# One kernel, one block: the first layer's projection, attention and routing written out as a single order of work on one Trainium2 core

## The chip, the cores and the metric

One core of one Trainium2 chip runs the whole kernel in a single launch. The metric is device time in microseconds (us). Engines: PE multiplies matrices into PSUM (the accumulator memory, 8 banks of 512 f32 columns for each partition), DVE (VectorE) and ACT (ScalarE) read PSUM and write SBUF, POOL (GpSimd) works in SBUF and issues indirect DMAs, SP issues the other DMAs. Each engine executes its own instruction stream in order and waits on semaphores.

## What is computed

Two layers of attention and a mixture of experts, each followed by x = layernorm(x + f(x)), over B, S, D = 4, 1024, 256. Only the first layer's attention and the choice of experts are touched:

```python
def _L0_attn_ref(x, WQ, WK, WV, WO):          # 16 heads of 16
    Q, K, V = (proj(WQ), proj(WK), proj(WV))
    scores = jnp.einsum('bhqk,bhsk->bhqs', Q, K) / jnp.sqrt(dk)
    scores = jnp.where(mask, scores, -jnp.inf)    # causal
    attn = jax.nn.softmax(scores, axis=-1)
    out = jnp.einsum('bhqs,bhsk->bhqk', attn, V)
    return jnp.einsum('bsf,df->bsd', out, WO)
def _L0_ffn_ref(x, gate_w, gate_b, w1, b1, w2, b2):   # E, K, C = 64, 3, 128
    logits = xf @ gate_w + gate_b
    top_l, top_i = jax.lax.top_k(logits, K)
    gates = jax.nn.softmax(top_l, axis=-1)
    pos = (jnp.cumsum(oh, axis=0) * oh).sum(-1) - 1
    buf = jnp.zeros((E, C, D), x.dtype).at[fe, pos].set(xf[tok], mode='drop')
```

## The kernel before

The 4096 tokens are eight units of 512. The first layer runs as four blocks, one after the other, with everything passed on through HBM.

**project** (L143 on): for each unit it transposes x, multiplies by WQ and WK (four tiles r of 128x512) and by WV, and splits each q and k value into three bf16 parts: the high part (ACT), the remainder (DVE), the middle part (ACT), the low part (POOL). Parts and values go to HBM.

**attend** (L313 on): 16 steps s, one for each batch and group of four heads. Of a step, pass 1 finds the row maxima of the scores: 38 tiles ("p1", PE into ps_1, DVE reduces them, L509, L512 and L632). Pass 2 recomputes the transposed scores with the maxima taken off ("s2", L521), ACT takes exp (L597), POOL masks the diagonal blocks (L622), PE multiplies by the values ("av", L536); a step has 12 such blocks n, the first four for its first half j = 0. The sums are copied out of ps_o (ACT for j = 0, L603; DVE for j = 1, L650), turned ("heads", L544), divided by DVE (L656) and stored in HBM. The maxima are turned ("max", L553) and put by two small DMAs into two rows of the operand (L447). Pass 1 of step s+1 is interleaved with pass 2 of step s by a plan that spreads DVE's columns over PE's work. PSUM: ps_1 has two banks, ps_2 four, ps_o one, ps_t one. PE's loop has three steps in its body and turns five times; the other engines' loops turn after each step (SP's after three). SP loads the operands of step s+3 (19 DMAs) when step s is over, and writes fill pieces of 1 MB between steps.

**route** (L802 on): for each unit it loads the heads' outputs and x, turns and multiplies by WO, adds x, takes layernorm (square root on ACT, L755), makes the logits, chooses three experts and their slots on DVE (L1069 to L1141), and scatters the rows by 12 indirect DMAs on POOL (L1023). It may start only when attend is over.

**experts** (L1145 on) then runs the 64 experts. Two experts' weights are loaded during route.

Of the kernel before, what the change touches and what calls it, by code (L numbers as in the profile page):

```python
# [83 lines left out]
def constants(nc, ctx):  # L84
# [8 lines left out]
        "own": st.sb("own", [FG, P]),  # L93
# [4 lines left out]
    with ExitStack() as tmp:  # L98
# [5 lines left out]
        def _(pool):  # L104
# [7 lines left out]
            d.did(pool.memset(c["own"][:], 1.0))  # L112
# [6 lines left out]
            for name in ("ident", "identb"):  # L119
# [8 lines left out]
            d.did(pool.affine_select(out=c["own"][:], in_=c["own"][:], compare_op=ALU.is_ge, fill=0.0,  # L128
                                     base=0, pattern=[[-DK, HG], [0, STRIP]], channel_multiplier=1))
            d.wait()  # L130
            d.did(pool.affine_select(out=c["own"][:], in_=c["own"][:], compare_op=ALU.is_ge, fill=0.0,
                                     base=DK - 1, pattern=[[DK, HG], [0, STRIP]], channel_multiplier=-1))
            d.wait()
# [9 lines left out]
def project(nc, c, w, ins, x_dram, dram):  # L143


    NT = CH // P
    PER = S // CH
    NSTORE = 6 + G
    with ExitStack() as ctx:
        st = Stage(nc, ctx, "p")  # L150
        xin = [st.sb(f"xin{p}", [P, NT, D]) for p in range(PER)]
        xT = st.sb("xT", [P, DT, CH])
        rest = [st.sb(f"rest{r}", [P, CH]) for r in range(4)]
        parts = [[st.sb(f"part{p}_{k}", [P, 4, CH], BF16) for k in range(3)] for p in range(PER)]
        vpad = [st.sb(f"vpad{p}", [P, NT, G, P]) for p in range(PER)]
        ps_x = st.ps("ps_x", [P, DT, CH])
        ps_qk = st.ps("ps_qk", [P, 4, CH])
        ps_v = st.ps("ps_v", [P, 2, 2, D])
        w_in = [st.sem(f"{k}_in") for k in w]
        x_loaded = [st.sem(f"x_loaded{p}") for p in range(PER)]  # L160
        stored = [st.sem(f"stored{p}") for p in range(PER)]
        xT_psum, xT_a, xT_v = st.sem("xT_psum"), st.sem("xT_a"), st.sem("xT_v")
        qk_psum, v_psum, v_ready = st.sem("qk_psum"), st.sem("v_psum"), st.sem("v_ready")
        hi_ready, rest_ready = st.sem("hi_ready"), st.sem("rest_ready")
        mid_ready, low_ready, pads = st.sem("mid_ready"), st.sem("low_ready"), st.sem("pads")
        block = ctx.enter_context(nc.Block())

        @block.sync
        def _(sp):

            for p in range(PER):
# [139 lines left out]
def attend(nc, c, dram):  # L311

    N = B * G
    NBUF = 3
# [2157 lines left out]
```

## Time and profile before

| | |
|---|---|
| Median of 3 runs | 2248.59 us (2240.16 to 2253.67) |
| Profiled execution, its own time | 2235.4 us |
| Its span (first to last instruction) | 2232.9 us |
| Mean granted TensorE clock | 0.896 |
| PE / DVE / ACT / POOL busy | 1799.6 / 990.4 / 818.2 / 487.4 us |

The span is what the trace covers; the time has 2.5 us around it. Times in the trace count from the span's start. The median of the runs is 13.2 us (0.6%) above the profiled execution. A busy PE is not a PE at its peak, since the ends of matmuls are modelled.

### The profile page before, as it was taken

Reading aid. Unit: us, or ns where it says so; the run is one execution under the profiler, and the core shown is the slowest. Engines: PE = TensorE matmul, PEld = TensorE weight load, DVE = VectorE, ACT = ScalarE, POOL = GpSimd, SP = SyncE. Lnnn points to the kernel's source line nnn. Section 1 sums busy time; section 2 is a strip of 40 time slices with the busy share of each in tenths; the row PEclk is TensorE's granted clock in tenths of the full one; section 3 lists DMA queues with packets and bytes.
Section 4 is the critical chain, followed back from the end, with each engine's and each line's share of the span. In section 5 each row is a group of like instructions: output and inputs, shape, how many; then the busy total and the mean of one; then the engine's idle time right before and its main releaser. Section 6 shows DMA issues by size and latency. Waiting matters only on the chain. (4 is left out here: it accounts for less than half of the span.)

```text
span 2232.9 us, 40084 instructions
## 1 busy us (share of the span) xinstructions
PE 1799.6 (81%) x13152; PEld 1300.3 (58%) x13152; DVE 990.4 (44%) x2697; ACT 818.2 (37%) x1717; POOL 487.4 (22%) x583
## 2 busy tenths in 40 slices
PE   6949988999997555499999999268888854999980
PEld 4513333333332444499999998146656654999970
DVE  3337877878774487111110110357766441111117
ACT  3404555555555221133333332134434321333322
POOL 3321111111111166200000000634554222111110
PEclk9958999999999676699999999589999976999995
DMA  5892655665731652499999996553433305224006
GB/s 162 256 149 41 142 106 130 133 111 114 160 50 30 186 171 67 158 340 346 342 342 346 343 345 221 172 86 75 103 83 59 47 22 175 87 85 136 17 16 222
DMA packets 312258, 344.71 MB, mean 154 GB/s; under 512 B 57796, under 2 KB 276091, under 8 KB 311488
## 3 DMA queue, kind: packets, MB, share of 16 engines
q1 hardware_dynamic: 297920, 316.81, 50.7%
q0 software_dynamic: 14208, 26.06, 4.2%
q8 instruction: 93, 1.52, 0.3%
q14 instruction: 37, 0.30, 0.0%
HBM read 252.36 MB, written 94.80 MB: 155 GB/s over the span
## 5 line engine op out<-in xcount | busy, mean ns | idle before, releaser
L597 ACT ACTIVATE a_prob<-a_ps 128x1024 f32<-128x1024 f32 (+3 forms) x384 | 301.7, 810 | 289.9 <-PE a_ps L521 287.2
L632 DVE TENSOR_REDUCE a_mpart<-a_ps 128x1 f32<-128x512 f32 (+3 forms) x432 | 271.3, 666 | 47.8 <-PE a_ps L512 28.2
L509 PE MATMUL a_ps<-a_kop,a_qop 96*128 96x512 bf16 (+3 forms) x768 | 249.7, 347 | 48.8 <-DMA a_val<-s_values 28.7
L1297 ACT ACTIVATE e_hT<-e_ps_h,ew_b 128x128 f32<-128x128 f32 x512 | 146.3, 369 | 308.2 <-PE e_ps_h L1273 308.2
L509 PEld LDWEIGHTS a_ps<-a_kop,a_qop 96*128 96x128 bf16 x768 | 76.4, 100 | 256.6 <-DVE a_mpart L632 150.9
L1894 POOL DMA_INDIRECT m_ans<-s_answers,k_gidx x96 | 91.7, 955 | 516.2 <-POOLq L2435 482.9
L521 PE MATMUL a_ps<-a_qop,a_kop 98*128 98x512 bf16 (+3 forms) x768 | 186.8, 332 | 16.5 <-issue 13.2
L622 POOL TENSOR_SCALAR_AFFINE_SELECT a_prob<-a_prob 128x512 f32<-128x512 f32 x128 | 81.6, 637 | 494.3 <-ACT a_prob L597 494.3
L536 PE MATMUL a_ps_o<-a_prob,a_val 128*32 128x512 f32 (+3 forms) x1536 | 163.3, 505 | 0.6 <-POOL a_prob L622 0.3
L2284 ACT ACTIVATE f_hT<-f_ps_h,ew_b 128x128 f32<-128x128 f32 x320 | 91.4, 369 | 189.3 <-PE f_ps_h L2266 189.3
L632 DVE TENSOR_REDUCE a_mlow<-a_ps 128x1 f32<-128x384 f32 (+3 forms) x176 | 107.8, 640 | 79.9 <-PE a_ps L512 74.0
L1273 PE MATMUL e_ps_h<-e_xT,ew_w 128*128 128x128 f32 x1024 | 121.2, 277 | 0.0
L1273 PE MATMUL e_ps_h<-e_xT,e_w 128*128 128x128 f32 x1024 | 119.6, 275 | 0.0
L1273 PEld LDWEIGHTS e_ps_h<-e_xT,ew_w 128*128 128x128 f32 x1024 | 118.6, 194 | 0.0
L1023 POOL DMA_INDIRECT s_slots<-r_y,r_sidx x96 | 94.5, 984 | 104.6 <-DVE r_sidx L1122 77.8
L1273 PEld LDWEIGHTS e_ps_h<-e_xT,e_w 128*128 128x128 f32 x1024 | 116.9, 192 | 0.1
L1249 PE MATMUL e_ps_y<-ew_w,e_hT 128*128 128x256 f32 x512 | 115.8, 379 | 0.0
L1249 PE MATMUL e_ps_y<-e_w,e_hT 128*128 128x256 f32 x512 | 115.6, 379 | 0.0
L2266 PE MATMUL f_ps_h<-f_xT,f_w 128*128 128x128 f32 x960 | 112.1, 275 | 0.0
L2266 PEld LDWEIGHTS f_ps_h<-f_xT,f_w 128*128 128x128 f32 x960 | 109.6, 192 | 0.1
L2245 PE MATMUL f_ps_y<-f_w,f_hT 128*128 128x256 f32 x480 | 108.4, 379 | 0.0
L512 PE MATMUL a_ps<-c_future,c_identb 128*128 128x128 bf16 x512 | 106.5, 232 | 0.0
(259 smaller groups left out, 2809.9 us busy)
## 6 DMA issues: line engine op xcount, KB each, us to landing
ew_w<-w SPq DMA_DIRECT2D x68, 1024.0 KB, 8.5
e_w<-w SPq DMA_DIRECT2D x64, 1024.0 KB, 8.2
a_qop<-s_qparts SPq DMA_DIRECT2D x192, 64.0 KB, 4.2
a_kop<-s_kparts SPq DMA_DIRECT2D x96, 128.0 KB, 4.7
f_w<-w SPq DMA_DIRECT2D x12, 1024.0 KB, 7.6
s_values<-p_vpad SPq DMA_DIRECT2D x32, 256.0 KB, 3.6
a_val<-s_values SPq DMA_DIRECT2D x16, 512.0 KB, 7.5
s_slots<-a_empty SPq DMA_DIRECT2D x8, 1024.0 KB, 10.1
```

What stands on the lines that cost most here:

```text
L509: mm = pe.matmul(dst, qop[p][0:KR, q // QT, h0 + h, (q % QT) * P:(q % QT + 1) * P], kop[p][0:KR, h0 + h, k0:k0 + kn], start=True, stop=not ...
L512: mm = pe.matmul(dst[:, kn - P:kn], c["identb"][:], c["future"][:], start=False, stop=True)
L521: mm = pe.matmul(ps_2[u][:, h, 0:w], kop[p][:, 2 * u + h, k * P:(k + 1) * P], qop[p][:, j, 2 * u + h, q0 - j * CH:q0 - j * CH + w], start= ...
L536: mm = pe.matmul(ps_o[sl, o0:o0 + w], val[p][:, k, sl], prob[:, n % 4, h, 0:w], start=(k == 0), stop=last)
L597: act.activation(prob[:, n % 4, 2 * u:2 * u + 2, 0:w], ps_2[u][:, :, 0:w], ACT.Exp, scale=DK ** -0.5).then_inc(exped, 1)
L632: dve.tensor_reduce(dst, src, AX.X, ALU.max).then_inc(maxed, 1)
L1023: pool.indirect_dma_start(dram[f"slots{layer}"], bass.IndirectOffsetOnAxis(ap=sidx[p][:, i, k:k + 1], axis=0), y[p][:, i, :], None, bounds ...
L1249: mm = pe.matmul(ps_y[t][:], hT[t][:, f, :], w2[p][:, f, :], start=(f == 0), stop=(f == FT - 1))
L1273: mm = pe.matmul(ps_h[t][f // 4][:, f % 4, :], w1[p][:, k, f * P:(f + 1) * P], xT[t][:, k, :], start=(k == 0), stop=(k == DT - 1))
L1297: act.activation(hT[t][:, f, :], ps_h[t][f // 4][:, f % 4, :], ACT.Gelu, bias=b1[:, e, f:f + 1]).then_inc(gelu_done, 1)
L2245: mm = pe.matmul(ps_y[t][:], hT[t][:, f, :], w2[p][:, f, :], start=(f == 0), stop=(f == FT - 1))
L2266: mm = pe.matmul(ps_h[t][f // 4][:, f % 4, :], w1[p][:, k, f * P:(f + 1) * P], xT[t][:, k, :], start=(k == 0), stop=(k == DT - 1))
```

## The change

project, attend and route become one block, layer_zero, with no loop. A list of atoms (plan) gives the order of the work, and every engine walks through it and takes what is its own. Three units are projected first; the other five, one atom at a time, stand between the blocks of attention steps 0, 2, 3, 6 and 7. The heads' outputs stay in SBUF (ao). The projection by WO with the residual (out_atoms) of units 0 to 5 stands in steps 4, 8 and 12, two units in each; layernorm, choice of experts and scatter (choose_atoms) of units 0 to 5 in steps 5, 6, 9, 10, 13 and 14; unit 6's out atoms in step 15; the rest comes after the last step. ps_1, ps_t and the PSUM of the other blocks become three banks used in turn (aux, class Turns) by p1, max, heads and all side atoms. The copies of ps_o for j = 1, of x transposed and of the values move from DVE to ACT, and so does the scaling of layernorm, whose inverse root DVE now finds by Newton steps (class Moments). Of the experts' weights one expert, not two, is loaded ahead. The core of the diff:

```diff
-def project(nc, c, w, ins, x_dram, dram):
...
-def attend(nc, c, dram):
...
-        ps_1 = [st.ps(f"ps_1{i}", [P, CH]) for i in range(2)]
-        ps_2 = [st.ps(f"ps_2{i}", [P, 2, CH]) for i in range(2)]
-        ps_o = st.ps("ps_o", [P, CH])
-        ps_t = st.ps("ps_t", [P, QT, P])
...
-            with pe.Fori(0, (N - 1) // NBUF) as j:
-                for p in range(NBUF):
-                    pe.wait_ge(loaded[(p + 1) % NBUF], 16 * NLOAD * (j + 1 + (p + 1) // NBUF))
-                    step(j * NBUF + p, p, full_plan)
-            step(N - 1, (N - 1) % NBUF, last_plan)
...
+    def project_atoms(u):
+        return [("xt", u, 0), ("xt", u, 1)] + [("qk", u, r) for r in range(4)] + [("v", u, 0), ("v", u, 1)]
+
+    def out_atoms(u):
+        return [("at", u, 0), ("at", u, 1), ("wo", u, 0), ("wo", u, 1)]
+
+    def choose_atoms(u):
+        return [("scale", u), ("yt", u, 0), ("yt", u, 1), ("lg", u, 0), ("exp", u), ("pos", u, 0), ("scatter", u)]
+
+    def side_of(s):
+
+        side = {n: [] for n in range(N2 + 1)}
+
+        def put(places, atoms):
+            for n, atom in zip(places, atoms):
+                side[n].append(atom)
+
+        b, g = divmod(s, G)
+        for u, at in ((3, 0), (4, 2), (5, 3), (6, 6), (7, 7)):
+            if s == at:
+                put((2, 3, 4, 5, 6, 8, 9, 10), project_atoms(u))
+        if b and g == 0:
+            put((2, 3, 4, 5), out_atoms(2 * b - 2))
+            put((7, 8, 9, 10), out_atoms(2 * b - 1))
+        if b and g in (1, 2):
+            put((2, 2, 3, 4, 8, 10, 12), choose_atoms(2 * b - 3 + g))
+        if s == N - 1:
+            put((9, 10, 11, 12), out_atoms(UNITS - 2))
+        return side
...
+            work += [(("s2", s, n, u), 3 * w_) for u in range(2)]
+            work += [(atom, 0) for atom in side[n]]
+            if n == QT + LAG:
+                work.append((("heads", s, 0), 512))
...
+    plan = project_atoms(0) + project_atoms(1) + project_atoms(2)
+    plan += [("p1", 0, i) for i in range(N1)]
+    plan.insert(plan.index(("p1", 0, NLOW + 1)) + 1, ("max", 0, 0))
+    plan += [("max", 0, 1)] + [("s2", 0, n, u) for n in range(LAG) for u in range(2)]
+    for s in range(N):
+        plan += [("begin", s)] + step_atoms(s)
+    plan += out_atoms(UNITS - 1) + choose_atoms(UNITS - 2) + choose_atoms(UNITS - 1)
+    TURNED = ("p1", "max", "heads", "xt", "qk", "v", "at", "wo", "yt", "lg", "pos")
...
+        ps_2 = [st.ps(f"ps_2{i}", [P, 2, CH]) for i in range(2)]
+        ps_o = st.ps("ps_o", [P, CH])
+        aux = Turns(st, "aux", [atom for atom in plan if atom[0] in TURNED], 3)
...
+            def load_residual(u):
+                if u >= NR:
+                    sp.wait_ge(scattered[u % NR], 16 * NT * K * (u // NR))
+                    sp.wait_ge(normed_out[u % NR], 16 * (u // NR))
+                sp.dma_start(y[u % NR][:], per_unit(tokens, u)).then_inc(y_in[u % NR], 16)
...
+            load_x(0)
+            for k in ("wq", "wk", "wv", "wo"):
+                sp.dma_start(w[k][:], ins[f"{k}0"].rearrange("(j p) f -> p j f", p=P)).then_inc(w_in, 16)
+            load_x(1)
+            sp.dma_start(gw[:], ins["gate0"].rearrange("(j q) e -> q j e", q=P)).then_inc(setup, 16)
+            sp.dma_start(gb[:], ins["gbias0"].rearrange("(o e) -> o e", o=1).to_broadcast([P, E])).then_inc(setup, 16)
+            for u in range(NR):
+                load_residual(u)
+            store_parts(0)
+            load_x(2)
+            store_parts(1)
+            for s in range(NBUF):
+                load(s)
+            load_x(3)
+            store_parts(2)
+            maxima_rows(0, 0)
+            maxima_rows(0, 1)
+            sp.wait_ge(emptied, 2)
+            for atom in plan:
+                if atom[0] == "begin":
+                    n = FIRST // G * min(atom[1], G) + 2 * max(atom[1] - G, 0)
+                    fill(PIECES[n:n + 2])
+                    if atom[1] in (2 * G, 3 * G):
+                        load_residual(HALVES * (atom[1] // G) - 2)
+                        load_residual(HALVES * (atom[1] // G) - 1)
+                    if atom[1] == N - 1:
+                        load_residual(UNITS - 2)
+                elif atom[0] == "max" and atom[1]:
+                    maxima_rows(*atom[1:])
+                elif atom == ("v", atom[1], 1) and atom[1] >= 3:
+                    store_parts(atom[1])
+                    if atom[1] + 1 < UNITS:
+                        load_x(atom[1] + 1)
+                elif atom[0] == "yt" and atom[2] == 1:
+                    store_normed(atom[1])
+                elif atom[0] == "heads" and atom[2] == 1:
+                    if atom[1] + NBUF < N:
+                        load(atom[1] + NBUF)
+                    if atom[1] == N - 2:
+                        ew.prefetch(sp)
+                    if atom[1] == N - 1:
+                        load_residual(UNITS - 1)
...
+            def copy_o(s, j):
+                act.wait_ge(used, N2 * s + (N2 if j else QT))
+                if s:
+                    aux.wait_full(act, ("heads", s - 1, j))
+                act.copy(o_sb[j][:], ps_o[:]).then_inc(o_copied[j], 1)
...
+            def scale(u):
+                act.wait_ge(norm.ready, u + 1)
+                for i in range(NT):
+                    last = act.activation(y[u % NR][:, i, :], y[u % NR][:, i, :], ACT.Identity,
+                                          bias=norm.shift[u % 2][:, i:i + 1], scale=norm.rs[u % 2][:, i:i + 1])
+                last.then_inc(y_ready, 1)
...
+                elif kind == "s2" and at[2] == 1 and at[1] in diag:
+                    select(*at[:2])
+                    for _ in range(8 if at[1] == QT - 1 else 1):
+                        if rows:
+                            scatter(*rows.pop(0))
...
+            def add_residual(u, v):
+                ps = aux.wait_full(dve, ("wo", u, v))
+                dve.wait_ge(y_in[u % NR], 16 * (u // NR + 1))
+                res = y[u % NR][:, 2 * v:2 * v + 2].rearrange("q n d -> q (n d)")
+                aux.empty(dve.tensor_tensor(res, ps[:], res, ALU.add), ("wo", u, v))
...
+                elif kind == "p1":
+                    maxima(*at)
+                    advance()
...
@@ -2424,10 +2235,8 @@
         gidx, gate = choices(nc, ctx, 0)
         with ExitStack() as lctx:
             w = weights(nc, lctx, 0)
-            project(nc, c, w, ins, tokens, dram)
-            attend(nc, c, dram)
-            ew = ExpertWeights(nc, lctx, ins, 0, 2)
-            route(nc, c, w, ew, ins, dram, tokens, gidx, gate, 0)
+            ew = ExpertWeights(nc, lctx, ins, 0, 1)
+            layer_zero(nc, c, w, ew, ins, dram, tokens, gidx, gate)
             experts(nc, c, ew, dram, 0)
 
         nc.clear_and_free_semaphores(list(LAYER_SEMS))
```

On PE, this is step 0, block 4, up to the first scores of block 5 (names: a_aux0 to 2 are the three banks, a_ps_10 and 11 the two of before, a_ps_20 and 21 the halves of ps_2, a_kop and a_qop the operands of a step, w0_wq the weights; L509 and L512 are now L615 and L618, L536 is L654, L521 is L640). Before:

```order
L505 REGISTER_ALU
L509 MATMUL a_ps_10<-a_kop1,a_qop1 128x512
L512 MATMUL a_ps_10<-c_future,c_identb 128x128
L530 REGISTER_ALU
L532 REGISTER_ALU
L536 MATMUL a_ps_o<-a_prob,a_val0 32x256 x4
L505 REGISTER_ALU
L509 MATMUL a_ps_11<-a_kop1,a_qop1 128x512
L512 MATMUL a_ps_11<-c_future,c_identb 128x128
L519 ISA
L521 MATMUL a_ps_20<-a_qop0,a_kop0 128x512 x2
```

and of the change:

```order
L615 MATMUL a_aux2<-a_kop1,a_qop1 128x512
L618 MATMUL a_aux2<-c_future,c_identb 128x128
L594 MATMUL a_aux0<-a_xT,w0_wq 128x512 x2
L654 MATMUL a_ps_o<-a_prob,a_val0 32x256 x4
L615 MATMUL a_aux1<-a_kop1,a_qop1 128x512
L618 MATMUL a_aux1<-c_future,c_identb 128x128
L640 MATMUL a_ps_20<-a_qop0,a_kop0 128x512 x2
```

A projection tile (L594) has come between a score block and the value product and takes one of the three banks; the register instructions have gone.

On SP, this is what follows the last output of a step: before, with the store of the heads and the fills behind the loads of the step three ahead,

```order
L439 DMA a_kop0<-s_kparts0 16x4x1024
L441 ISA
L441 DMA a_val0<-s_values0 128x8x128
L451 REGISTER_ALU
L453 ISA
L453 DMA s_heads0<-a_ao1 128x4x64
L459 ISA
L459 DMA s_slots0<-a_empty 1024x1x256
L459 DMA s_answers1<-a_empty 1024x1x256
```

and of the change, at the turn from step 7 to step 8 (a_y0 and a_y1 are the residual rows of units 2 and 3, s_answers1 a fill, a_mrow the maxima's rows):

```order
L512 DMA a_qop1<-s_qparts0 16x4x512 x2
L514 DMA a_kop1<-s_kparts0 16x4x1024
L516 DMA a_val1<-s_values0 128x8x128
L531 DMA s_answers1<-a_empty 1024x1x256 x2
L487 DMA a_y0<-x 128x4x256
L487 DMA a_y1<-x 128x4x256
L521 DMA a_qop0<-a_mrow0 1x16x128 x2
```

The heads' store has gone, and the residual rows stand behind the 19 loads and two fills. On DVE, the same step 8 reads those rows between its maxima:

```order
L913 TENSOR_REDUCE a_mlow<-a_aux0 128x1
L913 TENSOR_REDUCE a_mlow<-a_aux1 128x1
L944 TENSOR_TENSOR a_y0<-a_aux2,a_y0 128x512
L913 TENSOR_REDUCE a_mlow<-a_aux0 128x1
L913 TENSOR_REDUCE a_mlow<-a_aux1 128x1
L913 TENSOR_REDUCE a_mpart<-a_aux2 128x1
```

where before there were only maxima; every maximum behind the L944 waits with it.

## Rows read from the trace of the kernel before

**Rows 1.** Busy time in five stretches: project, attention's start, its steps, route, experts.

```profile
5.00:126.40 121.40, 94.34 (x320) 56.61 (x320) 41.70 (x76) 45.96 (x76) 36.85 (x33) 0.98 0.71 216
126.40:175.90 49.50, 25.00 (x82) 7.15 (x82) 25.16 (x43) 0.00 (x0) 12.13 (x5) 0.50 1.04 128
175.90:717.30 541.40, 502.58 (x3662) 200.40 (x3662) 400.97 (x725) 309.15 (x400) 81.56 (x128) 0.97 0.50 101
717.30:925.10 207.80, 94.75 (x496) 78.87 (x496) 123.81 (x473) 38.85 (x62) 94.46 (x96) 0.65 0.41 123
925.10:1383.00 457.90, 457.38 (x3152) 428.40 (x3153) 49.08 (x126) 145.34 (x505) 0.00 (x0) 0.99 0.98 337
```

**Rows 2.** Timeline of the start: projection, first loads, first tiles.

```profile
12.72 1.96 PE L220 MATMUL p_ps_x<-c_ident,p_xin 128*128 128x128 f32 x8 [12.72 <-DMA w_wv<-wv]
...
40.18 1.04 PE L220 MATMUL p_ps_x<-c_ident,p_xin 128*128 128x128 f32 x8
...
49.23 3.62 PE L237 MATMUL p_ps_v<-w_wv,p_xT 128*128 128x256 f32 x16
...
52.69 1.04 PE L220 MATMUL p_ps_x<-c_ident,p_xin 128*128 128x128 f32 x8
...
126.45 0.83 SPq L437 DMA_DIRECT2D a_qop<-s_qparts  x2
...
144.74 0.29 PE L509 MATMUL a_ps<-a_kop,a_qop 96*128 96x128 bf16 x1 [28.72 <-DMA a_val<-s_values]
...
175.94 1.86 PE L521 MATMUL a_ps<-a_qop,a_kop 98*128 98x512 bf16 x4 [1.91 <-DMA a_qop<-a_mrow]
```

**Rows 3.** ACT's timeline: the same copy in steps 1, 2 and 3.

```profile
224.09 0.58 ACT L603 COPY a_o_sb<-a_ps_o 128x512 f32<-128x512 f32 x1
256.88 0.58 ACT L603 COPY a_o_sb<-a_ps_o 128x512 f32<-128x512 f32 x1
295.78 0.58 ACT L603 COPY a_o_sb<-a_ps_o 128x512 f32<-128x512 f32 x1
```

**Rows 4.** Waits from 200 to 700 us: total us, times, longest.

```profile
PEld a_ps L509 <- DVE a_mpart L632: 133.8, 258, 0.8
```

**Rows 5.** PE's timeline inside a step: start, duration.

```profile
240.05 1.06 PE L536 MATMUL a_ps_o<-a_prob,a_val 128*32 128x512 f32 x8
241.05 0.39 PE L509 MATMUL a_ps<-a_kop,a_qop 96*128 96x512 bf16 x1
241.28 0.22 PE L512 MATMUL a_ps<-c_future,c_identb 128*128 128x128 bf16 x1
```

**Rows 6.** DVE's timeline for the choice of one unit in route.

```profile
778.44 0.42 DVE L1069 TENSOR_TENSOR r_lg<-r_ps_l,r_gb 128x256 f32<-128x256 f32 x1
...
788.18 0.17 DVE L1122 CAST r_sidx<-r_slot 128x12 int32<-128x12 f32 x1
...
791.22 0.36 DVE L1131 TENSOR_SCALAR r_valid<-r_slot 128x12 f32<-128x12 f32 x1 [0.16 <-DVE r_y L750]
...
792.71 0.17 DVE L1141 TENSOR_TENSOR k_gate<-r_ex,r_valid 128x12 f32 x1
```

**Rows 7.** Timeline of the end of route.

```profile
911.29 0.97 POOL L1023 DMA_INDIRECT s_slots<-r_y,r_sidx  x1 [0.30 <-issue]
912.57 0.98 POOL L1023 DMA_INDIRECT s_slots<-r_y,r_sidx  x1 [0.30 <-issue]
...
925.11 0.69 PE L1256 MATMUL e_ps_x<-c_ident,e_xs 128*128 128x128 f32 x2 [31.41 <-DMA e_xs<-s_slots]
```

**Rows 8.** SP's timeline: first and last of the 19 loads for one step.

```profile
279.43 0.93 SPq L437 DMA_DIRECT2D a_qop<-s_qparts  x2
...
290.97 0.39 SPq L441 DMA_DIRECT2D a_val<-s_values  x1
```

**Rows 9.** DMA issues: count, KB of each, us to landing.

```profile
s_slots<-a_empty SPq DMA_DIRECT2D x8, 1024.0 KB, 10.1
r_xr<-x SPq DMA_DIRECT2D x8, 512.0 KB, 5.0
```

More of the change, by code:

```diff
@@ new lines, in scores1 @@
+            def scores1(s, i):
+                h0, nh, q, k0, kn = pass1[i]
+                p = s % NBUF
+                ps = aux.claim(pe, ("p1", s, i))
+                if i == 0:
+                    pe.wait_ge(loaded[p], 16 * NLOAD * (s // NBUF + 1))
+                last = k0 + kn == (q + 1) * P
+                for h in range(nh):
+                    dst = ps[:, h * kn:(h + 1) * kn]
+                    mm = pe.matmul(dst, qop[p][0:KR, q // QT, h0 + h, (q % QT) * P:(q % QT + 1) * P],
+                                   kop[p][0:KR, h0 + h, k0:k0 + kn], start=True, stop=not last)
+                    if last:
+                        mm = pe.matmul(dst[:, kn - P:kn], c["identb"][:], c["future"][:], start=False, stop=True)
+                aux.fill(mm, ("p1", s, i))
@@ L964, in _ @@
-            steps(pe, first, step)
+                        pe.matmul(out, c["ones"][:], chosenb[:, o, :], start=False, stop=False)
+                    mm = pe.matmul(out, c["ones"][:], count[:], start=False, stop=True)
+                aux.fill(mm, ("pos", u, 0))
+            pe.wait_ge(w_in, 16 * 4)
+            for atom in plan:
+                kind, at = atom[0], atom[1:]
+                if kind == "xt":
+                    turn_x(*at)
+                elif kind == "qk":
+                    project(*at)
+                elif kind == "v":
+                    project_v(*at)
+                elif kind == "p1":
+                    scores1(*at)
+                elif kind == "max":
+                    turn_max(*at)
+                elif kind == "s2":
+                    scores2(*at)
+                elif kind == "av":
+                    values(*at)
+                elif kind == "heads":
+                    turn_heads(*at)
+                elif kind == "at":
+                    turn_a(*at)
+                elif kind == "wo":
+                    project_out(*at)
+                elif kind == "yt":
+                    turn_y(*at)
+                elif kind == "lg":
+                    logits(at[0])
+                elif kind == "pos":
+                    positions(at[0])
```

1374 lines of the change are left out of this document (549 added, 825 removed).

## The prediction

> **What bounds the kernel now.** I read the busy times by stretch first [rows 1]. The first layer up to its experts has four stretches: 121 us of projection, 50 us in which attention gets started, 541 us of attention steps and 208 us of routing. PE is busy 93% of the steps (502.6 of 541.4) but only 46% of the routing, at a granted clock of 0.65 there against 0.97; in the start stretch it is at 0.50. In the experts' 458 us PE is never free, so what comes after 925 us is only shifted by the change. The gain can therefore come from projection, start and routing, about 380 us together, and must be paid for in the steps.
>
> How full are the steps? ACT's copy of ps_o comes 32.8 us apart from step 1 to step 2, and 38.9 from 2 to 3, where PE's loop turns [rows 3]: a turn costs 6.1 us, and four lie between steps. In the waits, PE's weight loads for pass 1 stood behind DVE's maxima 258 times for 133.8 us in 500 [rows 4], while DVE was busy only 401 of 541 us. So the two wait for each other over two banks. The floors for one step: on PE, 512 bf16 columns take 0.23 us and a value block of 512 columns 1.00 us [rows 5]; a step has 44 times 512 columns in pass 1 with its masks, 36 times in pass 2 and 9 value blocks, so 10.1 + 8.3 + 9.0, and some 1.3 for the turned heads: 28.7 us. On DVE 401/15.2 = 26.4, less 0.7 for the copy that goes to ACT: 25.7. ACT has 309/15.2 = 20.3. PE has some 4 us a step free, DVE 7, ACT 12.
>
> **The start.** One unit of projection takes 12.5 us (40.18 to 52.69), nearly all of it PE's 94.3/8 = 11.8 us of work [rows 1, 2]. The second began at 40.18 - 12.5 = 27.7 and the eighth at 27.7 + 6 x 12.5 = 102.7, and attention's first tile came at 144.74, 42 us later: the unit, its stores landing, then 18.3 us from the first load at 126.45 to the last [rows 2]. The first step now needs only the first two units; the third is done while the loads run. First tile at 27.7 + 42 = 70. From it to the first pass 2 was 31.2 us (to 175.94) for 25.2 us of DVE work [rows 1, 2]; with a third bank I take 28, so pass 2 starts at 98 rather than 176. Gain **78 us** (bounds 71, if stores and loads crowd each other, and 82, if DVE's 25 us is all).
>
> **The steps.** They get side work. By floors, in us of PE / DVE:
> - projection of a unit: 11.8 / 2.8 (a quarter of rows 1's 41.7/8 = 5.2 goes to ACT with the two copies; more on DVE changes nothing, as PE leads);
> - out of two units: on PE 2 x (1.0 + 3.6), by the eight transposes and the sixteen passes of the same shape [rows 2]; on DVE route has 123.8/8 = 15.5 a unit [rows 1], of which the choice is 9.9 + 1.7 = 11.6 [rows 6], about 1.2 of that a wait; that leaves 5 for residual and layernorm. The Newton steps add small instructions, each about 0.2 apart [rows 6], and the scaling goes to ACT: 5.8 a unit, 11.6 for two;
> - choice of a unit: PE about 3.5 (94.75 x 0.65 / 8 = 7.7 at full clock less 4.6, rounded up), DVE 10.5.
>
> ACT's share (a copy is 0.58 us [rows 3]; at most a dozen for a unit) stays under its 12 free. With the base of 28.7 / 25.7: steps 0, 2, 3, 7 are PE-bound at 40.5; steps 4, 8, 12 tie at 37.9 / 37.3; steps 5, 9, 10, 13, 14 are DVE-bound at 36.2; step 6 has both, 44.0; steps 1 and 11 have nothing, 28.7; the last was 541.4 - 15 x 32.8 - 4 x 6.1 = 25 and gets unit 6's out atoms behind ACT's exps. Above the floors before were 4 us a step. The third bank takes some of that away; atoms that PE claims a bank for and that ACT must empty after its exps bring some back. I take 1 us for the steps without side work and for projection, 3 for the others, where DVE leads and where PE waits at the first transposes of y until ACT has scaled it: 4 x 41.5 + 2 x 29.5 + 3 x 41 + 5 x 39.3 + 47 + 26 = 617.5.
>
> To this comes one new wait. At the turn to steps 8 and 12 SP issues 19 loads, which takes 11.9 us (279.43 to 290.97 and its own 0.4) [rows 8], in step 8 also two fills, and then only the residual rows that DVE's first addition needs about 10 us into the step. A 512 KB load lands in 5.0 us, a fill in 10.1 [rows 9]. If it overtakes the fills it is there at 19 us, if it lands behind them at 24: a stall of 9 to 14 us in step 8, and 17 - 10 = 7 in step 12. All maxima queue behind that addition on DVE, and PE's claims behind them. I take 12 + 7 = **19**. By the ordering the Trainium skill gives in "DMA: Bandwidth & Descriptors", section "Queues, rings and completion order" (each engine of the sixteen consumes its ring in order), the higher bound would hold and the sum be 2 us longer; the landing times of SP's queue here do not decide it. The steps then take 637 us where they took 541: cost **96** (the floors alone add up to 583, with the stall 602: cost 61).
>
> **The end.** 207.8 us of route become a tail: unit 7 out, units 6 and 7 chosen. From the last heads: 0.7 division, 5.6 transposes and WO, 1.0 residual, 4.4 moments, 2.3 scaling, 2.8 transposes and copy, 3.0 logits at the lower clock, 9.9 choice: 30 us to the first scatter. Scatters go 1.28 us apart, 24 of them 30.7 [rows 7]; the second unit's slots are ready by about 44, in time. From the last scatter to the experts' first matmul 925.11 - 912.57 - 0.98 = 11.6 [rows 7]. In all 73. Gain **134** (bounds 124 if the clock stays low and the second unit comes late, 140).
>
> **At nothing.** The heads' stores and reloads: hidden in the steps, in route counted above. 0.6 us of constants. The loads and fills in the steps: needed three steps ahead. Half of POOL's scatters, ten a step: POOL is busy 81.6 of 541 us, and DVE waits for its low parts only in steps 6 and 7 (2 us, within the 3). One expert instead of two loaded ahead: 2 MB at the 337 GB/s of that stretch is 6.6 us more of transfer at its start, covered by PE's 7.2 us an expert (457.9/64), since each weight buffer is filled three experts ahead; 6.6 if that cover is gone.
>
> **Sum:** 78 - 96 + 134 = 116 us. Profiled execution 2235.4 - 116 = 2119. The median of the runs lies 13.2 above the profiled one: 2248.6 - 116 = **2132**. With 1 us of doubt in each of 16 steps and 7 us in the two ends the likeliest case runs from 2110 to 2155.
>
> **Rivals.**
> - *The bank and the constants pay more.* PE's waits for DVE nearly vanish with three banks, and the register instructions between its matmuls are gone. Then the steps run at their floors with the stall, 602: a gain of 151 and 2098, with better ends 2085. For it: 133.8 us of waits [rows 4]. Against: atoms come in order on five engines.
> - *Side atoms hold banks.* 92 atoms in the steps take one of three banks each (40 of projection, 28 of out, 24 of choice). ACT empties most of them, in order behind two exps of up to 1 us. If each costs 0.6 us more than I took, 55 us: 2187.
> - *Slower.* The same mechanism at full price: each bank held until both exps of a block are done, some 2 us with PE standing. It decides from 116/92 = 1.26 us an atom: 2249 and above, 2317 at 2 us. Against it: PE still has scores and value blocks that need no aux bank.
> - *The work only moves.* The steps are so full that projection and routing cost there what they cost outside. For projection that is already nearly so (11.8 of 12.5); for routing 25 us a unit would have to come in where PE has 8 and DVE 16; no row speaks for it, and it falls together with the rival above.
>
> **How the numbers follow.** Likeliest case 0.57, floors 0.17, half price 0.19, full price 0.07, of which 0.05 end slower by over 0.5% and 0.02 within it; 0.5% (11 us) is about what a measurement of this kernel can tell from no change. So faster 0.93, same 0.02, slower 0.05. The range leaves out the full price and the ends of the neighbours: 2075 to 2190.
>
> **What would show it.** First pass 1 tile at 70, first pass 2 block at 98; copies of ps_o for j = 0 about 41 us apart in the steps with projection, 29 to 30 in step 1; in step 8 an addition of the residual on DVE that waits about 12 us for a DMA; the experts' first matmul at about 809; experts again 458 us. Wrong it would be through long waits of PE on ACT for aux in the steps, through a tail over 85 us, or through DMA waits on PE at the experts' start.

## The result, and the profile after

The changed kernel takes 2219.1 us (median; 2210.1 to 2219.4) where the kernel before took 2246.8 in the same comparison: a ratio of 0.987, 95% interval 0.983 to 0.991. It is faster, by some 28 us, not by the 116 that I forecast, and lies above the range. The profiled execution took 2210.07 us against 2235.4, with a span of 2208.4.

The busy times by stretch: projection of the first units (from 20 us on, the first unit's matmuls begin at 12.85), attention's start, its steps, the tail that is left of route, the experts. Columns as in [rows 1]: microseconds, then busy time (and number of instructions) of PE, PE's weight loads, DVE, ACT and POOL, then granted clock, DMA share, GB/s.

```profile
20.00:66.70 46.70, 29.56 (x105) 18.08 (x103) 7.61 (x11) 17.96 (x33) 13.76 (x12) 0.88 0.78 174
66.70:105.50 38.80, 21.61 (x83) 7.70 (x84) 23.06 (x43) 0.00 (x0) 0.00 (x0) 0.54 1.11 186
105.50:823.30 717.80, 623.78 (x4252) 284.31 (x4253) 478.14 (x1107) 373.09 (x532) 175.41 (x220) 0.94 0.51 113
823.30:897.20 73.90, 19.06 (x109) 16.67 (x107) 29.46 (x127) 7.88 (x16) 23.72 (x24) 0.57 0.11 35
897.20:1366.80 469.60, 466.28 (x3200) 435.93 (x3200) 49.00 (x128) 147.25 (x513) 0.00 (x0) 1.00 0.96 334
```

The third row is the one that counts: the steps take 717.8 us, where before they took 541.4 and the forecast had 637. PE is busy 121 us longer in them than in [rows 1], and for about 94 us it is not busy; its clock stands at 0.94. The tail is 73.9 us as forecast. So the sum reads 70.5 (start) - 176.4 (steps) + 133.9 (end) = 28.0 us at the experts' first matmul, and about 2.7 of that is lost among the experts: they take 469.6 us. Here [rows 1] and the forecast's "458 us" mislead, since their last row ends at 1383.0 us and PE's last matmul of these experts ends at 1392.0. Like for like the experts took 466.9 us before.

Who PE waits for in the steps: the waits of PE alone (us in total, times, longest).

```profile
PE a_aux L615 <- DVE a_y L944: 23.4, 2, 14.8
PE a_ps L640 <- DMA a_qop<-a_mrow: 23.1, 4, 14.5
PE a_aux L688 <- ACT a_y L795: 15.1, 6, 2.7
PE a_aux L615 <- DVE a_mpart L913: 11.6, 30, 0.6
PE a_aux L628 <- DVE a_mhigh L917: 9.2, 15, 1.7
PE a_aux L586 <- DMA a_xin<-x: 8.5, 2, 6.4
```

No single wait makes up the missing 81 us. Four kinds hold most of it: residual rows (two of 14.8 and 8.6 us, seen as a wait for DVE's addition at L944), the rows of maxima, the scaling of y, and the input of a unit to be projected. In the second row 14.5 of the 23.1 us belong to the start.

**The start.** The timeline of SP and PE from the first pass 1 tile to the first pass 2 block.

```profile
66.70 0.26 PE L615 MATMUL a_aux<-a_kop,a_qop 96*128 96x128 bf16 x1 [16.38 <-DMA a_val<-s_values]
...
85.13 9.57 SPq L495 DMA_DIRECT2D s_qparts<-a_part  x3
94.75 1.60 SPq L495 DMA_DIRECT2D s_kparts<-a_part  x3
96.44 4.38 SPq L501 DMA_DIRECT2D s_values<-a_vpad  x4
100.86 2.94 SPq L521 DMA_DIRECT2D a_qop<-a_mrow  x4
...
105.46 1.86 PE L640 MATMUL a_ps<-a_qop,a_kop 98*128 98x512 bf16 x4 [14.52 <-DMA a_qop<-a_mrow]
```

The first tile comes at 66.7 (forecast 70), the first pass 2 block at 105.5 (forecast 98). PE stands for 14.5 us. The rows of maxima are queued on SP behind the third unit's ten stores, whose issue takes 16 us here. The stores are only part of it: in experiment 7, where the rows stand ahead of them, the slow issue falls on the rows and PE still waits 8.2 us.

```profile
85.97 7.77 SPq L521 DMA_DIRECT2D a_qop<-a_mrow  x4
93.79 2.09 SPq L495 DMA_DIRECT2D s_qparts<-a_part  x3
```

**Step 8.** SP, DVE and PE around the first residual addition, then the windows there (columns as above).

```profile
494.73 6.19 SPq L531 DMA_DIRECT2D s_answers<-a_empty  x2
501.03 3.19 SPq L487 DMA_DIRECT2D a_y<-x  x2
```

```profile
509.67 0.69 DVE L944 TENSOR_TENSOR a_y<-a_aux,a_y 128x512 f32<-128x512 f32 x1 [16.83 <-DMA a_y<-x]
```

```profile
510.42 0.61 PE L615 MATMUL a_aux<-a_kop,a_qop 96*128 96x512 bf16 x1 [14.85 <-DVE a_y L944]
```

```profile
492.00:500.00 8.00, 3.57 (x23) 1.97 (x22) 0.84 (x2) 1.12 (x2) 0.00 (x0) 0.93 1.13 113
500.00:508.00 8.00, 0.00 (x0) 0.00 (x0) 0.00 (x0) 0.00 (x0) 0.00 (x0) 0.50 1.12 335
508.00:516.00 8.00, 5.58 (x17) 3.17 (x21) 3.64 (x7) 1.02 (x1) 0.00 (x0) 0.50 0.34 119
```

This is the forecast's new wait, and it is seen where it was expected: DVE stands at the addition, all maxima behind it, PE behind them, in the end all engines. DVE begins to wait at 492.8 us, 7.1 us after SP issued the first of the 19 loads; the forecast had 10. And the stall has a second price that I did not count: the granted clock is at 0.50, that is 1.2 instead of 2.4 GHz, in the row in which PE stands and in the next, in which it works again.

**The tail.** POOL's first and last scatter, the experts' first tile, and the second expert's.

```profile
854.69 0.99 POOL L858 DMA_INDIRECT s_slots<-a_y,a_sidx  x1 [33.44 <-DVE a_sidx L1005]
...
884.45 0.97 POOL L858 DMA_INDIRECT s_slots<-a_y,a_sidx  x1 [0.30 <-issue]
...
897.17 0.69 PE L1156 MATMUL e_ps_x<-c_ident,e_xs 128*128 128x128 f32 x2 [35.35 <-DMA e_xs<-s_slots]
...
906.70 0.44 PE L1156 MATMUL e_ps_x<-c_ident,e_xs 128*128 128x128 f32 x2 [2.75 <-DMA e_xs<-s_slots]
```

31.4 us to the first scatter (forecast 30), 30.7 for the 24 of them, 11.7 to the first matmul: the three links of the forecast. The last row is new against [rows 7]: the second expert's slots arrive 2.75 us late.

**The other signs.** ACT's copies of ps_o for j = 0 stand at 170.71, 206.63 and 259.97 us in steps 1, 2 and 3: 35.9 and 53.3 us apart, where the forecast had 29 to 30 from step 1 (the 35.9 hold some of step 2's projection) and about 41 with projection. The experts' first matmul comes at 897, not at 809. Of the three signs of being wrong that the prediction named, PE did not wait long on ACT to empty a bank, the tail was not over 85 us, and the DMA wait at the experts' start was 2.75 us: none of them pointed at what went wrong.

### The profile page after: what moved, and what is told of

Read it like the earlier page. It is cut to its first block and busy times, and to the rows that moved or that the text cites. A ratio compares the mean times of both kernels' runs of the same rounds, so it can differ in the third digit from the quotient of the medians.

```text
span 2208.4 us, 36743 instructions
## 1 busy us (share of the span) xinstructions
PE 1786.4 (81%) x13152; PEld 1290.4 (58%) x13152; DVE 939.2 (43%) x2673; ACT 825.4 (37%) x1764; POOL 486.6 (22%) x580
## 5 line engine op out<-in xcount | busy, mean ns | idle before, releaser
L615 PE MATMUL a_aux<-a_kop,a_qop 96*128 96x512 bf16 (+3 forms) x768 | 240.0, 349 | 56.7 <-DVE a_y L944 23.4
L913 DVE TENSOR_REDUCE a_mpart<-a_aux 128x1 f32<-128x512 f32 (+3 forms) x432 | 269.5, 661 | 36.7 <-PE a_aux L618 19.6
L615 PEld LDWEIGHTS a_aux<-a_kop,a_qop 96*128 96x128 bf16 x768 | 76.9, 100 | 237.1 <-issue 96.6
L640 PE MATMUL a_ps<-a_qop,a_kop 98*128 98x512 bf16 (+3 forms) x768 | 189.4, 336 | 24.8 <-DMA a_qop<-a_mrow 23.1
L1173 PE MATMUL e_ps_h<-e_xT,e_w 128*128 128x128 f32 x1536 | 179.4, 275 | 0.0
L1173 PEld LDWEIGHTS e_ps_h<-e_xT,e_w 128*128 128x128 f32 x1536 | 175.4, 192 | 0.1
L654 PE MATMUL a_ps_o<-a_prob,a_val 128*32 128x512 f32 (+3 forms) x1536 | 166.1, 513 | 0.0
L1149 PEld LDWEIGHTS e_ps_y<-e_w,e_hT 128*128 128x128 f32 x768 | 142.3, 190 | 17.4
L913 DVE TENSOR_REDUCE a_mlow<-a_aux 128x1 f32<-128x384 f32 (+3 forms) x176 | 105.2, 637 | 102.2 <-PE a_aux L618 99.4
L640 PEld LDWEIGHTS a_ps<-a_qop,a_kop 98*128 98x128 bf16 x768 | 65.8, 101 | 81.6 <-issue 20.7
L858 POOL DMA_INDIRECT s_slots<-a_y,a_sidx x96 | 94.4, 983 | 62.5 <-DVE a_sidx L1005 36.3
L618 PE MATMUL a_aux<-c_future,c_identb 128*128 128x128 bf16 x512 | 106.6, 232 | 0.0
## 6 DMA issues: line engine op xcount, KB each, us to landing
s_slots<-a_empty SPq DMA_DIRECT2D x8, 1024.0 KB, 11.7
```

The lines of the kernel that those rows point to most:

```text
L615: mm = pe.matmul(dst, qop[p][0:KR, q // QT, h0 + h, (q % QT) * P:(q % QT + 1) * P], kop[p][0:KR, h0 + h, k0:k0 + kn], start=True, stop=not ...
L618: mm = pe.matmul(dst[:, kn - P:kn], c["identb"][:], c["future"][:], start=False, stop=True)
L640: mm = pe.matmul(ps_2[u][:, h, 0:wd], kop[p][:, 2 * u + h, k * P:(k + 1) * P], qop[p][:, j, 2 * u + h, q0 - j * CH:q0 - j * CH + wd], star ...
L654: mm = pe.matmul(ps_o[sl, o0:o0 + wd], val[s % NBUF][:, k, sl], prob[:, n % 4, h, 0:wd], start=(k == 0), stop=(k == QT * (j + 1) - 1))
L858: pool.indirect_dma_start(dram["slots0"], bass.IndirectOffsetOnAxis(ap=sidx[u % 2][:, i, k:k + 1], axis=0), y[u % NR][:, i, :], None, boun ...
L913: aux.empty(dve.tensor_reduce(dst, ps[:, 0:nh * kn].rearrange("p (h k) -> p h k", h=nh), AX.X, ALU.max), ("p1", s, i))
```

## The experiments

All are edits of the changed kernel. Two theories stood at the beginning. A: PE bounds the steps, and side work costs what PE is busy with it and the waits that the trace names. B, the prediction's rival: side atoms hold the three shared banks, at some 0.9 us each (the missing 81 us over 92 atoms; the rival as recorded had 0.6). Besides the times I give the length of the steps, from the first pass 2 block to the end of PE's last turned heads, as one row of the windows (columns as above). Each such row comes from one profiled execution.

**1. Projection ahead of attention.** All work is done.

```diff
-        for u, at in ((3, 0), (4, 2), (5, 3), (6, 6), (7, 7)):
-            if s == at:
-                put((2, 3, 4, 5, 6, 8, 9, 10), project_atoms(u))
...
-    plan = project_atoms(0) + project_atoms(1) + project_atoms(2)
+    plan = []
+    for u in range(UNITS):
+        plan += project_atoms(u)
...
-            return spare_parts if u == 1 else parts
+            return spare_parts if u % 2 else parts
```

> The changed kernel (2219 us), except that the projections of units 3 to 7 stand ahead of attention again, with two sets of part buffers in turn; all work is done. Theory A (PE is the bound in the steps, and side work costs what PE is busy with it: 64 us for projection, plus 8 us of waits for its input): the steps fall from 718 to about 645 us, the first pass 2 block comes 66 us later, at 172, and the whole is about the same, 2212 us. Theory B (side atoms hold the shared banks, 0.9 us each beyond PE's work, 40 atoms): the steps fall by 36 us more, to about 610, and the whole to 2176. If PE's idle time in the steps (93 us) stays, both are wrong.

2181.8 us, ratio to the kernel before 0.973 (0.970 to 0.976).

```profile
166.40:790.00 623.60, 552.71 (x4051) 247.41 (x4052) 462.53 (x1086) 339.15 (x472) 153.26 (x200) 0.96 0.50 104
```

The pass 2 block comes 61 us later, and yet the whole is 37 us faster than the change: five projections cost 94.2 us in the steps (717.8 - 623.6), 18.8 each, and 12.2 each ahead of them by the pass 2 block. That 12.2 flatters: the change's own start holds the wait of 14.5 us, here it is 6.7. The first pass 1 tile moves from 66.7 to 135.6 us, 13.8 for each unit. Moving projection into the steps was a loss. The steps lie between A (645) and B (610), and PE's idle time in them fell from 94 to 71 us.

**2. and 3. Without output and choice of units 0 to 5; and without any side work.** These leave out work as their expectations say: the tail does two units only, and rows that are not routed stay zero. One unit's four out atoms stay in the last step in both. Two runs each.

```diff
-        if b and g == 0:
-            put((2, 3, 4, 5), out_atoms(2 * b - 2))
-            put((7, 8, 9, 10), out_atoms(2 * b - 1))
-        if b and g in (1, 2):
-            put((2, 2, 3, 4, 8, 10, 12), choose_atoms(2 * b - 3 + g))
         if s == N - 1:
-            put((9, 10, 11, 12), out_atoms(UNITS - 2))
+            put((9, 10, 11, 12), out_atoms(0))
```

> The changed kernel without output projection, residual, layernorm and choice of units 0 to 5 (12 scatters are left for each of two units; the others' rows stay zero): the steps hold projection only and one unit's out atoms in the last step. Theory A: the steps lose PE's 33 + 23 us of work, 23 us of waiting for residual rows and 15 of waiting for the scaling, 94 in all, and come to 620 to 625 us; the whole to about 2125. Theory B: 52 atoms at 0.9 us more, 575 us and 2078.

> Both of these: projection ahead of attention, output and choice of units 0 to 5 left out, so the steps are attention alone, unrolled, on three banks. The prediction's floor: 28.7 us a step and 1 more, 467 us for all sixteen. Theory A (PE's records add up to 31.4 us a step whatever stands between): 502 us of PE and 1 to 2 us a step of waits, 520 to 530 us.

2080.4 and 2047.7 us. For experiment 2 the total is B's (2078) and far from A's (2125), and the steps lie between the two (575 and 620 to 625). The steps of the two:

```profile
103.00:690.40 587.40, 551.78 (x3879) 238.18 (x3880) 394.52 (x728) 344.39 (x478) 104.17 (x148) 0.97 0.57 116
```

```profile
167.00:657.30 490.30, 480.14 (x3679) 203.11 (x3680) 381.86 (x708) 310.25 (x418) 81.55 (x128) 0.99 0.57 106
```

Output and choice cost 133 us in the steps (623.6 - 490.3; 130 with projection there: the two do not get in each other's way). Attention alone takes 490, and ACT's copy of ps_o shows an even pace:

```profile
243.56 0.58 ACT L769 COPY a_o_sb<-a_ps_o 128x512 f32<-128x512 f32 x1
...
274.28 0.58 ACT L769 COPY a_o_sb<-a_ps_o 128x512 f32<-128x512 f32 x1
```

30.7 us a step. Against A: it put 520 to 530 here, as if PE's busy time were fixed; PE is busy 480 us, not 502. So its busy time is no fixed price; experiment 9 shows it carrying waits for banks. Against the forecast: it had 29.5 for this step, with 28.7 as the floor.

**4. Two shared banks instead of three.** Turns(..., 3) becomes Turns(..., 2).

> The changed kernel with two shared banks instead of three. Theory A (the banks are not what limits): PE meets DVE's maxima again as in the kernel before, about 1 us a step, and each side atom may cost some tenths: 2235 to 2260 us. Theory B (banks held by side atoms set the pace): each of the 92 atoms then blocks half of pass 1's banks, 1 us or more each, 2310 us and up.

2291.2 us, ratio 1.019 (1.014 to 1.025): slower than before. The steps take 785.7 us, 68 more. Between the theories again; experiment 9 divides the 68.

```profile
107.10:892.80 785.70, 657.90 (x4251) 277.09 (x4252) 485.31 (x1106) 378.59 (x532) 176.13 (x220) 0.94 0.47 103
```

**5. The residual loads before the loads and fills.**

```diff
                 if atom[0] == "begin":
...
-                    if atom[1] in (2 * G, 3 * G):
-                        load_residual(HALVES * (atom[1] // G) - 2)
-                        load_residual(HALVES * (atom[1] // G) - 1)
...
                 elif atom[0] == "heads" and atom[2] == 1:
+                    if atom[1] + 1 in (2 * G, 3 * G):
+                        load_residual(HALVES * ((atom[1] + 1) // G) - 2)
+                        load_residual(HALVES * ((atom[1] + 1) // G) - 1)
                     if atom[1] + NBUF < N:
                         load(atom[1] + NBUF)
```

> The changed kernel (2219 us) with one thing moved in SP's program: the two residual loads of steps 8 and 12 stand before the 19 loads and the fills instead of behind them. If the stalls of 14.9 and 8.6 us at the residual additions come from SP's order, both vanish, and with them the half clock that follows: 28 us, 2191. Rival: the loads only change places, what stood behind them (operands, rows) is late instead, or DVE's other work takes the stall: under 10 us.

2189.1 us, ratio 0.976 (0.973 to 0.980). The steps, and the same 8 us in which all engines stood:

```profile
105.60:789.60 684.00, 614.23 (x4251) 279.48 (x4252) 477.96 (x1106) 372.67 (x532) 175.39 (x220) 0.97 0.53 118
```

```profile
500.00:508.00 8.00, 6.71 (x42) 2.58 (x38) 7.69 (x28) 4.16 (x5) 0.00 (x0) 1.00 1.12 300
```

33.8 us are gone from the steps, for stalls of 23.4: the other 10 are what followed them. The half clock is part of it: from 508 to 516 us PE was busy 5.58 us at 0.50, which at full clock would be about 2.8 (an estimate from that row).

**6. y turned two blocks behind its scaling.**

```diff
-            put((2, 2, 3, 4, 8, 10, 12), choose_atoms(2 * b - 3 + g))
+            put((2, 4, 4, 5, 9, 10, 12), choose_atoms(2 * b - 3 + g))
```

> The changed kernel with the transposes of y two value blocks behind the scaling instead of in the same one. If PE only waits for ACT's four scalings there (2.5 us, six times), 10 to 15 us are gained: 2207. Rival: the choice comes later by as much, DVE must finish it at once before the exponentials, and the maxima wait instead: no gain.

2199.5 us, ratio 0.980 (0.978 to 0.982). The 15 us of waits for ACT's scaling are gone, and the steps are 10.4 us shorter. The median fell by 19.6, the profiled execution by 10.2; the steps explain the second figure only:

```profile
105.90:813.30 707.40, 619.47 (x4251) 282.54 (x4252) 479.68 (x1107) 373.63 (x532) 175.95 (x220) 0.95 0.51 114
```

The rival holds in part: the choice is squeezed, and PE now waits for maxima that stand behind it.

```profile
PE a_aux L615 <- DVE a_mlow L913: 10.8, 7, 1.6
```

**7. All moves of order, projection still in the steps. 8. The same with projection ahead.** Experiment 7 is 5, 6 and 10 together (10's diff is below), 8 is 1, 5 and 6.

> All moves of order together, projection still in the steps: residual loads early, y turned later, the first rows of maxima before the third unit's stores, the next unit's input before the stores of the one before. Named waits of 23 (residual) + 15 (scaling) + 7 (start) + 8 (input) us and the half clock after them, about 10: 2158 us. If projection in the steps cost 18.9 us a unit against 12.2 ahead of them only because of such waits, this run comes within 8 us of the next one. If it is the sharing of PE and banks that costs, the next one is faster by 20 us or more.

> Projection of all units ahead of attention (2182 us), with the residual loads early and y turned later: 38 to 43 us less, 2141.

2149.2 us, ratio 0.957 (0.954 to 0.960), and 2143.7 us, ratio 0.955 (0.954 to 0.957). The steps:

```profile
99.40:755.70 656.30, 605.36 (x4251) 277.35 (x4252) 479.60 (x1106) 372.75 (x532) 175.63 (x220) 0.99 0.55 126
```

```profile
168.20:751.10 582.90, 541.92 (x4051) 243.32 (x4052) 462.86 (x1086) 339.11 (x472) 153.00 (x200) 0.99 0.54 111
```

The two lie 5.5 us apart, within the 8 that I had set for waits and far from the 20 for sharing. This decides between the theories. The atoms, the banks and their order of turns are nearly the same in 7 as in the change; only the order on SP and the place of four atoms of the choice differ. Yet 61.5 us are gone from the steps (33.8, 10.4 and 19.2 singly, so they nearly add up), the clock is back at 0.99, and a projection costs 14.7 us there instead of 18.8 ((656.3 - 582.9) / 5), against 13.8 ahead of them (168.2 - 99.4, over five, as by the first tile in experiment 1). Once the order is mended, its place hardly matters. Output and choice cost 92.6 us (582.9 - 490.3) instead of 133.

**9. Attention alone on two banks.**

Experiments 3 and 4 in one.

> Attention alone in the steps, as in the run that came to 490 us, but on two shared banks (output and choice of units 0 to 5 left out again). The kernel before took 541.4 on two banks with four turns of the loop, 24.4 us: 517 without them. If the third bank is worth what is left, this run's steps take about 517; if the unrolled code itself is what made the steps shorter, they stay near 490. With side work in the steps, two banks cost 68 us: what this run costs less than that is the side atoms' share.

2092.5 us. The steps:

```profile
167.00:703.60 536.60, 504.88 (x3679) 195.09 (x3680) 393.68 (x708) 317.75 (x418) 81.53 (x128) 0.99 0.53 98
```

The third bank is worth 46.3 us to attention alone, 2.9 a step. That is 22 less than the 68 of experiment 4: with a bank less, each of the 92 side atoms loses 0.24 us on average. PE's busy time is 24.7 us longer here than on three banks (504.88 against 480.14) for the same 3679 instructions at the same clock: part of what is booked as work is waiting for banks. And on two banks the steps take 537 against 541 before, though the four loop turns are gone. I had expected 517 or 490. By ACT's copies the turns cost 22 us before (6.1, 5.0, 6.1 and 5.1), and a step takes 33.8 here where between turns it took 32.8. The maxima and heads, which had a bank of their own before (ps_t), now share with pass 1; that this makes the 1.0 us a step is not shown, since copies and code changed too. The weight loads' waits from 200 to 600 us, with two banks and (second fence) with three:

```profile
PEld a_aux L600 <- DVE a_mpart L898: 88.4, 192, 0.8
PEld a_aux L600 <- DVE a_mlow L898: 43.3, 96, 0.8
```

```profile
PEld a_aux L600 <- DVE a_mpart L898: 32.1, 78, 0.8
```

**10. First rows of maxima before the stores; each input before the stores of the unit before.**

```diff
             load_x(3)
-            store_parts(2)
             maxima_rows(0, 0)
             maxima_rows(0, 1)
+            store_parts(2)
...
-                    store_parts(atom[1])
                     if atom[1] + 1 < UNITS:
                         load_x(atom[1] + 1)
+                    store_parts(atom[1])
```

> The changed kernel (2219 us) with the first step's rows of maxima before the third unit's stores, and each unit's input loaded before the stores of the unit before it. First pass 2 block at 99 instead of 105.5, the 8 us of waits for input gone with some 3 us of half clock: 2202. Rival: the stores are late instead, and the operands of later steps with them: no change.

2189.1 us, ratio 0.975 (0.973 to 0.976). Pass 2 starts at 96.5, 9 us earlier, 2.7 of them since the first tile came at 64.0, which the edit does not touch (in experiment 7 it came at 67.0 and pass 2 at 99.4). Of the wait of 14.5 us at the start 8.3 stay. The steps:

```profile
96.50:795.10 698.60, 614.93 (x4251) 280.87 (x4252) 477.45 (x1106) 372.68 (x532) 175.42 (x220) 0.96 0.53 119
```

19.2 us less, more than the 11 expected: the waits for input (8.5 us) have vanished, those for rows of maxima in the steps fell from 8.6 to 3.5, and what ran at the low clock behind them is gone. In the change it looks like this, behind one of the two waits for input; a value block otherwise takes 1.06 us [rows 5].

```profile
243.56 1.09 PE L586 MATMUL a_aux<-c_ident,a_xin 128*128 128x128 f32 x4 [6.37 <-DMA a_xin<-x]
244.58 1.94 PE L654 MATMUL a_ps_o<-a_prob,a_val 128*32 128x512 f32 x8
```

**11. and 12. A shorter tail, with projection ahead and in the steps.**

```diff
-            put((9, 10, 11, 12), out_atoms(UNITS - 2))
+            put((7, 7, 8, 8), out_atoms(UNITS - 2))
+            put((10, 11, 11, 11, 12), choose_atoms(UNITS - 2)[:5])
...
-    plan += out_atoms(UNITS - 1) + choose_atoms(UNITS - 2) + choose_atoms(UNITS - 1)
+    plan += out_atoms(UNITS - 1) + choose_atoms(UNITS - 2)[5:] + choose_atoms(UNITS - 1)
```

> The run with projection ahead and the two fixes (2144 us), and besides: unit 6's output and choice begun within the last step, unit 7's output ahead of unit 6's positions, and the slots of four experts loaded before any weight. The tail of 74 us falls to about 60 (unit 7's slots no longer set by two choices in a row; 24 scatters then set it), the experts' 2.7 us of waiting goes: 2127.

> The same tail and slots with projection in the steps and all four moves of order (2149 us): 2133. If projection costs the same in the steps as ahead once the waits are gone, this one and the one before stay within 8 us.

2148.8 us, ratio 0.957 (0.956 to 0.958), and 2150.5 us, ratio 0.957 (0.955 to 0.959): a miss, no faster than 8 and 7. The steps and the tail of experiment 11:

```profile
167.00:764.70 597.70, 552.14 (x4084) 251.54 (x4085) 469.18 (x1109) 342.25 (x478) 153.38 (x200) 0.98 0.53 110
764.70:827.40 62.70, 15.37 (x77) 12.45 (x75) 24.42 (x104) 4.63 (x10) 23.73 (x24) 0.53 0.08 26
```

The tail is 11 us shorter than in experiment 8 and the steps are 14.8 longer; the experts begin at 827.4 against 824.8. ACT's copies stand at the same distances in both up to the last step's (735.2 us), so what I put into the last step delayed its last heads, and unit 7 hangs on them. But the two come out within 2 us of each other, as expected.

The best kernel is experiment 8, 2143.7 us, 4.5% below the kernel before.

## Why the prediction was wrong

**The start** (78 forecast, 70.5 measured) and **the end** (134, 133.9) came out nearly in size. The end did so by its three links. In the start two errors met: the first tile came 3.3 us early, and from it to pass 2 it took 38.8 us, not 28, since PE stood 14.5 us for the rows of maxima. That is near the lower bound of 71, "if stores and loads crowd each other", but what crowded was SP's queue. Experiment 10 gave back 9 us, 7 gave back 6; 8 us of wait stayed.

**The step that failed is the sum of the steps**, "4 x 41.5 + 2 x 29.5 + 3 x 41 + 5 x 39.3 + 47 + 26 = 617.5" with its stall of 19: 636.5 against 717.8. With what the prediction charged to each part (base 15 x 29.5 + 26 = 468.5; projection 4 x 12 and 12 of step 6; output and choice 3 x 11.5 + 5 x 9.8 + 5.5), the runs give:

| part of the steps, us | forecast | measured | over | from |
|---|---|---|---|---|
| attention alone | 468.5 | 490.3 | 21.8 | experiment 3 |
| residual rows' stall | 19 | 33.8 | 14.8 | 5 |
| output and choice without it | 89 | 99.5 | 10.5 | 1, 3, 5 |
| projection of five units | 60 | 94.2 | 34.2 | 1, 7, 8 |
| sum | 636.5 | 717.8 | 81.3 | |

- *Attention alone.* The floor was counted in columns; the "1 us for the steps without side work" above it was too little: 2.0 a step (30.7), though the third bank pays 2.9. The last step I had at 26 takes 29.8.
- *The stall.* PE's wait of 12 us in step 8 and 7 in step 12 came as 14.8 and 8.6 (DVE's own as 16.8 and 10.3). In step 8 the two fills landed 10.7 and 13.4 us after their issue, at 505.4 and 508.8 us, and the first residual rows at 509.6, behind both: 23.9 us after the first load was issued, where the higher bound had 24. By the ordering that the Trainium skill gives in "DMA: Bandwidth & Descriptors", section "Queues, rings and completion order", this higher bound was to hold, and the trace agrees for these transfers. Part of it is issue: SP took 6.2 us to issue the fills. The rest, 10 us, is what followed each stall.
- *Output and choice.* In good order (experiment 8) they cost 92.6, so their sum was sized well. Its parts were not: against experiment 3 DVE is busy 13.5 us longer a unit (forecast 16.3) and PE 10.3 (forecast 8.1), so part of the fit is luck. The other 6.9 us go with the scaling of y ahead of its transposes (10.4 by experiment 6 alone), which I had seen and put into the 3 us of a step.
- *Projection.* Forecast 12 a unit, measured 18.8. In good order it is 14.7: PE is busy 12.7 of it and idle 2.0, of which 0.8 are waits for rows of maxima that stayed; what makes the rest is open. The remaining 4.2 a unit go with the waits for its own input and for rows of maxima, both late on SP behind ten stores. Under "At nothing" I had written: "The loads and fills in the steps: needed three steps ahead." That holds for the operands of attention, but not for what stood in the same queue behind them and was needed at once.

So the main fault is one of kind: I sized each step by the busy time of PE and DVE and gave the queue that feeds them all (SP) one stall, where it caused three sorts. They and the scaling cost 61.5 us in the steps and 6 to 9 at the start. Of the 61.5 the forecast had 19, so 42.5 of the 81.3 us are theirs; the other 38.8 are attention alone (21.8), projection in good order (13.4) and output and choice (3.6).

**The rivals.** "The floors" (602 us with the stall) is refuted: the best order with all work in the steps reached 656, on three banks and with the four kinds of waits mostly gone. The measured 2219 lies midway between "Side atoms hold banks" (2187) and "Slower" (2249 and above), but the mechanism is another: the waits of PE's matmuls on ACT in the steps are the scaling (15.1 us) and 2.2 us besides, none of them for ACT to empty a side atom, and all that is left over the forecast once the order is mended is 73.4 - 60 in projection and 92.6 - 89 in output and choice, 17 us for 92 atoms, 0.18 each and not 0.6 or 1.26. "The work only moves" is what happened to projection, where I gave it no chance of its own.

**At nothing.** With one expert loaded ahead instead of two there are 2.75 us of wait at the second expert's slots, against 6.6 if the cover were gone. With the slots ahead of the weights (experiments 11, 12) 1.3 and 1.1 us of it are left, so it is the order of slots and weights more than the bytes. No edit of the changed kernel loads two experts ahead.

**Open.** PE's busy time on attention's own instructions was 500 us in the change's steps, 488 in experiment 7's and 477 in experiment 3's (each row of PE's timeline counted up to the start of the next), with the same instructions. The first difference goes with the clock (0.94 against 0.99). In 7 and 3 the clock is the same; that difference goes with the side work. Experiment 9 shows that a bank less moves this time by 25 us; whether side atoms move it in the same way was not tried, nor was a fourth bank.

## What to carry to other kernels

When side work goes into a loop that is nearly full, list for each queue what is issued ahead of each transfer that is needed soon, above all the queue's stores and fills: here each of two changes of order on one queue (30 us) was worth as much as the whole reordering of the work (28). Then price each kind of side work by a run with that kind outside and a run with none, since only these showed that projection cost 18.8 us inside and 13.8 outside. Measure the outside by a mark that no wait of the other kernel shifts. And charge a stall of the matmul engine with more than its length: here 34 us came back for 23 of waiting.

## What the runs showed of the hardware

- A stall leaves the clock low. PE stood until 510.4 us, and the granted clock was 0.50 from 500 to 516; after a wait of 6.4 us a value block took 1.94 us instead of 1.06, at a granted clock of 0.50 from 243 to 247.
- The issue of a DMA on SP can take far longer than usual behind many others. Three stores of 256 KB took 9.57 us at 85 us, behind 57 loads and one input that SP had issued from 49 us on, and 1.45 us at 230 us in the same program, where no DMA was under way from 224 to 229. Two fills of 1 MB took 6.19. In experiment 7 the rows of maxima stand in the stores' place and take 7.77, and the same stores behind them 2.09, with the DMA engines as busy (share 1.18 from 93.8 to 96 us, against 1.14 from 85 to 95 in the change): so it goes by the place in the queue and not by what is issued. What limits it is not shown.
- The second layer is the same code in all kernels here, and from the end of the first layer's experts it took 841 to 857 us in the profiled executions: 841 before the change, 842 after it, 841 in experiment 8, 857 in 3 and 11. In the second 105 us behind the experts the granted clock was 0.90 in experiment 8 and 0.84 in 11. One execution of each kernel was profiled, so whether this goes by kernel or by execution is not shown; the profiled executions of 8 and 11 are 17 us apart, their medians 5. So two profiled executions are compared by their stretches and not by their totals. The first fence is experiment 8, the second experiment 11 (PE busy, clock, DMA share, GB/s).

```profile
1398.70:1503.70 105.00, 90.71 (x944) 0.90 0.47 96
```

```profile
1400.20:1505.20 105.00, 88.83 (x899) 0.84 0.43 88
```
